# Three reorderings in a four-layer gated network: clears, a half-wise attention, turned expert rows

**Trace summary.** One profiled execution on the slowest core, in us unless ns is written; L12 is line 12 of the kernel. 1 busy time (PEld: TensorE's weight loads), 2 busy tenths in 40 slices (PEclk: granted clock), 3 DMA queues, 4 the chain that ended last, 5 costly groups with the idle time before them and its releaser, 6 DMA issues.

```text
span 932.7 us, 14641 instructions
## 1 busy us (share of the span) xinstructions
PE 730.4 (78%) x5332; PEld 503.7 (54%) x5332; DVE 552.8 (59%) x1280; ACT 372.7 (40%) x674; POOL 350.4 (38%) x373
## 2 busy tenths in 40 slices
PE   4997799993648788777788995196596549999997
PEld 2435464562535555555565784164255527778776
DVE  3796857337789999999647553665696550000004
ACT  3002023222369989898622232233374302221120
POOL 3751120463317767777500742440041044000124
PEclk9897899997778978997788998598697759999999
DMA  6311126897009999999920485500004114343413
GB/s 221 132 57 46 23 53 194 218 135 68 1 4 174 188 154 188 155 181 161 178 93 23 136 147 177 173 9 0 1 1 181 45 54 136 132 148 106 130 65 118
DMA packets 139443, 102.79 MB, mean 110 GB/s; under 512 B 109826, under 2 KB 124412, under 8 KB 137326
## 3 DMA queue, kind: packets, MB, share of 16 engines
q1 hardware_dynamic: 130472, 79.10, 35.1%
q0 software_dynamic: 7984, 22.16, 11.9%
q10 hardware_dynamic: 918, 0.62, 0.2%
HBM read 65.34 MB, written 11.33 MB: 82 GB/s over the span
## 4 chain that ended last, share of the span: by engine, by line
PE 33%; issue 13%; DVE 11%; POOL 4%; ACT 4%; DMA 3%; POOLq 0%; DVEq 0%; ACTq 0%
PE psum L2276 7%; PE psum L2296 5%; PE psum L1608 3%; DVE xnT L1399 2%; PE psum L214 2%; PE psum L1885 2%; ACT both L1292 2%; PE psum L1208 2%; PE psum L1623 1%; PE psum L2301 1%; POOL both L561 1%; DMA both<-both 1%; PE psum L614 1%; PE psum L628 1%; DMA both<-grouped_y_dram,idx 1%
## 5 line engine op out<-in xcount | busy, mean ns | idle before, releaser
L1399 DVE TENSOR_SCALAR_CACHE_REDUCE xnT<-psum,both 128x1024 bf16<-128x1024 f32 x128 | 157.9, 1281 | 16.1 <-PE psum L1208 15.9
L1119 POOL TENSOR_SCALAR both<-both 128x1024 f16<-128x1024 f32 x128 | 133.7, 1044 | 83.6 <-ACT both L1292 76.0
L1292 ACT ACTIVATE both<-psum,both 128x1024 f32<-128x1024 f32 x128 | 153.6, 1209 | 14.5 <-DVE xnT L1399 14.1
L1208 PE MATMUL psum<-both 128*128 128x512 bf16 x256 | 88.2, 432 | 31.7 <-ACT both L1292 26.9
L2373 DVE COPY both<-psum 128x256 f32<-128x256 f32 (+1 forms) x21 | 8.0, 381 | 130.5 <-PE psum L2296 120.2
L1229 PEld LDWEIGHTS psum<-both 128*128 128x128 f16 x1024 | 63.9, 99 | 28.3 <-issue 12.8
L2276 PE MATMUL psum<-both 128*128 128x320 f32 x256 | 75.4, 449 | 3.8 <-ACT both L549 3.8
L1229 PE MATMUL psum<-both 128*128 128x16 f16 x1024 | 68.5, 172 | 9.9 <-DVE xn L1408 6.9
L561 POOL DMA_INDIRECT both<-moe_y_dram,moe_idx_from x48 | 46.1, 960 | 75.0 <-DMA moe_y_dram<-both 49.2
L2337 ACT ACTIVATE both<-psum 128x320 f32<-128x320 f32 x64 | 28.0, 437 | 110.4 <-PE psum L2276 110.4
L1230 PE MATMUL psum<-both,minus_base 128*128 128x16 f16 x1024 | 66.9, 170 | 0.0
(11 more groups left out here) (379 smaller groups left out, 1543.3 us busy)
## 6 DMA issues: line engine op xcount, KB each, us to landing
both<-in_l_experts SPq DMA_DIRECT2D x50, 384.0 KB, 3.9
both<-in_l_experts SPq DMA_DIRECT2D x16, 1024.0 KB, 5.6
grouped_y_dram<-both SPq DMA_DIRECT2D x31, 128.0 KB
ctok<-in_ctx SPq DMA_DIRECT2D x2, 1024.0 KB, 8.3
both<-kpad_dram SPq DMA_DIRECT2D x1, 2048.0 KB, 8.1
moe_xn_dram<-xn POOLq DMA_DIRECT2D x4, 512.0 KB, 3.9
moe_y_dram<-both POOLq DMA_DIRECT2D x7, 256.0 KB, 5.1
both<-both SPq DMA_TRANSPOSE x96, 3.6
```

Of the source, the lines that this page charges most:

```text
L1119: nc.gpsimd.tensor_scalar(r2[n % RSLOTS2], e2[:, n % ESLOTS2, :], 255.0, HALF_BASE, ALU.mult, ALU.add).then_inc(sem("r2_ready"), 1)
L1208: last = nc.tensor.matmul(bank[2 * (n % SRING2) + half], qz2[:, h % 2, h // 2, t * P:(t + 1) * P], kT2[:, h // 2, half * 512:(half + 1) * ...
L1292: nc.scalar.activation(e2[:, n % ESLOTS2, :], scores_at(n), ACT.Exp, bias=bias2[:, n:n + 1], scale=s2[:, t * H2 + h:t * H2 + h + 1], accum ...
L1399: nc.vector.tensor_scalar(scaled2[n % 2], scores_at(n), ns2[:, t * H2 + h:t * H2 + h + 1], None, ALU.mult, ALU.min, accum_out=bias2[:, n:n ...
```

**Timings so far.**

| what | value |
| --- | --- |
| median of three runs | 931.1 us (930.13 to 933.47) |
| the profiled execution | 934.41 us, span 932.7 us, granted clock 0.871 |
| PE, DVE, ACT, POOL busy | 78%, 59%, 40%, 38% of the span |
| PE busy in 600 to 625 us, 800 to 932 us | 21.55 of 25 us, 125.03 of 132 us |

**Reference program.**

```python
# x, ctx: (8, 128, 256) f32; eight tiles of 128 rows
x = x + tanh(g_xattn[0]) * L0_xattn(ctx, ctx, layernorm(x))     # long convolution
x = x + tanh(g_ffn[0])   * L0_ffn(layernorm(x))                 # 32 experts, capacity, + shared
x = x + tanh(g_xattn[1]) * L1_xattn(layernorm(x), ctx)          # attention 2: 16 heads, quantised q, k, v
x = x + tanh(g_ffn[1])   * L1_ffn(layernorm(x))                 # 16 experts, top 2, grouped, + shared
x = x + tanh(g_xattn[2]) * L2_xattn(layernorm(x), mask, ctx, ctx)   # "attention 3"
x = x + tanh(g_ffn[2])   * L2_ffn(layernorm(x))                 # weights rounded to three values
x = x + tanh(g_xattn[3]) * L3_xattn(layernorm(x), ctx, mask)
x = x + tanh(g_ffn[3])   * L3_ffn(layernorm(x))                 # 8 experts, top 2, capacity 320 rows

def L2_xattn(x, ...):          # its keys and values are those of x; one head of 256
    Q = x @ Wq.T + bq; K = x @ Wk.T + bk; V = x @ Wv.T + bv
    return softmax(Q @ K.T / 16 + mask) @ V

def L3_ffn(x, Wg, w1, w2):     # dispatched: 8 experts x 320 rows of x
    h = relu(einsum('ecd,edf->ecf', dispatched, w1))
    expert_out = einsum('ecf,efd->ecd', h, w2)
    ...
```

**Modification.** In attention 2 Pool waits for all eight normalised tiles before the clear of qa2, and for both casts of the queries before the two clears of qz2. Ahead of attention 3, VectorE does the first half's layer norm at gathers 7 to 9 and not at 12 and 13; TensorE multiplies the first half's queries and keys between the transposes of the two halves, then the first half's values, and then the second half's; the values go to other PSUM banks, and ScalarE follows in the same order, with the second half's root after two of the first evacuations. In the last layer the second part of a group is turned after chunk 6 of 8 and not after chunk 7, and the eight experts wait for 1, 2, 2, 3, 4, 4, 5 and 5 turned groups, which are those that hold their rows, where they waited for 1, 2, 3, 4, 5, 5, 5 and 5.

```diff
@@ attention 2, Pool
             moe0.wait(pool, "added", NT * K0)
+            pool.wait_ge(sem("xn_ready"), NT * 3)
             nc.gpsimd.memset(qa2.rearrange("p t h r -> p (t h) r")[:, :, 3 * HD2:ROWS], 0.0).then_inc(sem("pads2_ready"), 1)
             pool.wait_ge(sem("pads2_ready"), 1)
+            pool.wait_ge(sem("qa2_ready"), 2)
             nc.gpsimd.memset(qz2_words[ROWS:P, 0], 0.0).then_inc(sem("pads2_ready"), 1)
             nc.gpsimd.memset(qz2_words[0:ROWS, 1], 0.0).then_inc(sem("pads2_ready"), 1)
@@ gathers ahead of attention 3, VectorE
-                if n == 12:
+                if n == 7:
+                    gam_vector(dve, seq)
+                if n == 8:
                     ln_begin(dve, seq, 4, 0)
-                if n == 13:
-                    gam_vector(dve, seq)
+                if n == 9:
                     ln_finish(dve, seq, 4, 0)
@@ attention 3, TensorE (queries_keys and values are the loops of before, for one half)
-            ln_tensor(pe, 4)
-            pe.wait_ge(sem("l2x_loaded"), L2X_LOADS)
-            for half in range(2):
...
-            for t in range(NT):
...
+            def first_half():
+                pe.wait_ge(sem("l2x_loaded"), L2X_LOADS)
+                queries_keys(0)
+
+            ln_tensor(pe, 4, first_half)
+            values(0)
+            queries_keys(1)
+            values(1)
             pe.wait_ge(sem("qk4_ready"), 8)
             pe.wait_ge(sem("v4_ready"), 4)
             attn4.tensor(pe)
@@ attention 3, ScalarE
-            ln_scalar(act, 4)
...
+            root(0)
+            evacuate_T(act, xnT, sem("xnT_blocks"), sem("xnT_ready"), turned(4), 0)
             act.wait_ge(sem("l2x_loaded"), L2X_LOADS)
...
+            queries_keys(0, 0)
+            root(1)
+            queries_keys(0, 1)
+            evacuate_T(act, xnT, sem("xnT_blocks"), sem("xnT_ready"), turned(4), 1)
+            values(0)
+            values(1)
+            queries_keys(1, 0)
+            queries_keys(1, 1)
+            values(2)
+            values(3)
@@ last layer
-        TURN7_AFTER = (4, FC7 - 1)
+        TURN7_AFTER = (4, FC7 - 2)
...
-                        moe7.wait(pe, "rowsT_ready", min(e + 1, len(moe7.groups)) * DC)
+                        moe7.wait(pe, "rowsT_ready", -(-(e + 1) * C7 // (4 * P)) * DC)
```

More of the change, by code:

```diff
@@ L1877, in l2x_tensor, with queries_keys @@
         def l2x_tensor(pe):
-            ln_tensor(pe, 4)
-            pe.wait_ge(sem("l2x_loaded"), L2X_LOADS)
-            for half in range(2):
+            def queries_keys(half):
                 pe.wait_ge(sem("xnT_ready"), 16 + 2 * half + 2)
@@ L1887, in l2x_tensor, with values @@
                         last.then_inc(sem("qk4_done"), 1)
-            for t in range(NT):
[L1889 to L1896, removed]
+            def values(half):
+                for t in range(4 * half, 4 * half + 4):
+                    if t % 2 == 0:
+                        pe.wait_ge(sem("qk4_ready"), 1 + t // 2)
+                    ps = bank[4 + t // 2][:, t % 2 * D:(t % 2 + 1) * D]
+                    nc.tensor.matmul(ps, first_row[:], bv4[:], start=True, stop=False)
+                    for c in range(DC):
+                        last = nc.tensor.matmul(ps, xnT[:, c, t * P:(t + 1) * P], wx4[:, 2, c, :], start=False, stop=(c == DC - 1))
+                    if t % 2:
+                        last.then_inc(sem("v4_done"), 1)
+            def first_half():
[5 more added lines that the diff above has]
+            values(1)
             pe.wait_ge(sem("qk4_ready"), 8)
@@ L1901, in l2x_scalar, with root, queries_keys, values @@
         def l2x_scalar(act):
-            ln_scalar(act, 4)
-            act.wait_ge(sem("l2x_loaded"), L2X_LOADS)
[L1904 to L1912, removed]
+            def root(part):
+                lo, hi = ln_parts(4)[part]
+                act.wait_ge(sem("var_ready"), ln_roots(4) + part + 1)
+                nc.scalar.activation(std[:, lo:hi], var_eps[:, lo:hi], ACT.Sqrt).then_inc(sem("std_ready"), 1)
+            def queries_keys(half, j):
+                for f in range(DC):
+                    act.wait_ge(sem("qk4_done"), 4 * half + 2 * j + f + 1)
+                    nc.scalar.activation((qT4, kT4)[j][:, f, half * 512:(half + 1) * 512], bank[4 - 4 * half + 2 * j + f], ACT.Identity,
+                                         bias=bqk4[:, j, f:f + 1]).then_inc(sem("qk4_ready"), 1)
+            def values(b):
+                act.wait_ge(sem("v4_done"), b + 1)
+                nc.scalar.copy(v4[:, 2 * b:2 * b + 2, :].rearrange("p t d -> p (t d)"), bank[4 + b]).then_inc(sem("v4_ready"), 1)
+            root(0)
+            evacuate_T(act, xnT, sem("xnT_blocks"), sem("xnT_ready"), turned(4), 0)
+            act.wait_ge(sem("l2x_loaded"), L2X_LOADS)
+            queries_keys(0, 0)
[8 more added lines that the diff above has]
+            values(3)
             attn4.scalar(act)
```

**After the run.** The kernel now needs 1.6% less time.

The changed kernel takes 916.4 us (median of four, 913.91 to 920.43), where the one before takes 930.6 (929.93 to 933.47): ratio 0.984, 95% interval 0.9814 to 0.9867, so 14.2 us less. Its profiled execution took 915.78 us with a span of 914.0 us and a granted clock of 0.882.

The account below looks back on a forecast made before the run. The prediction took TensorE's next work, in each of three reordered places, to be on the path that sets the end. 3 + 4 + 3.1, about 10 us off 931.1, gave 921.0 us, 8 in 10 between 916.5 and 926.5.

Parts of the forecast that it names:

- 3 us for the clears: Attention 2: with Pool's clears behind the normalised tiles, 4.6 us won, about 2 us given back; 3 us taken.
- 4 us for attention 3: Attention 3: the first half's queries and keys fill the wait for the second; end near 628.7, not 632.7.
- 3.1 us for the last layer: Layer 3: a copy of turned rows, stopping each of four experts 0.77 us, hides behind matmuls: 3.1 us gained.
- the query projection start 4.6 us sooner: Attention 2: ScalarE's copies of key pairs come first, so the query projection starts near 240.6, not 245.2.
- about 2 us are given back: Attention 2: if the two long clears, 7 us in all, hold up VectorE's query-pair copies, two wait, losing about 2 us.
- The forecast's analogy from the tiles to the copies: Attention 2: long clears might hold up eight 0.69 us query-pair copies as they held up four tiles (1.38 to 6.85 us).
- first products at about 601.6: Attention 3: normalised rows near 598, not 600.6, so the first half's queries and keys begin at about 601.6.
- The rival: Attention 2: clears block query-pair copies for 7 us, its loop loses 7 us more; little won in attention 3: near 934 us.

**Why the kernel got faster, and where the forecast was off.**

**Main cause.** Three waits of TensorE went away, each in its own stage: 4.3 us where Pool's clears no longer hold up the layer norm of attention 2 (40.0 to 35.7 us), 5.5 us where TensorE multiplies attention 3's first half while the second is still being normalised (53.7 to 48.2 us), and 4.0 us where four experts no longer wait for a copy of turned rows (four times 1.0). That is 13.8 of the 14.2 us measured. Each part made alone gave its stage the same gain. As whole kernels they took 5.9, 7.7 and 5.9 us less than the kernel before by their medians, together 19.5 us and so more than the 14.2 of all three; with intervals 5 to 6 us wide the split rests on the stages of the traces and not on these medians. The forecast was about 10 us, 921.0 with a range down to 916.5; the measured 916.4 lies just under it. Direction and places held, and all three terms of the sum were too small: 3 us for the clears (4.3 measured), 4 us for attention 3 (5.5) and 3.1 us for the last layer (4.0), together 3.7 us.

**The clears.** The forecast had the query projection start 4.6 us sooner (4.8 measured, from the last add), and this held; the stage kept 4.3 of it, as the projection then ran at a granted clock of 0.81 and not 0.84 and took 8.85 us and not 8.37. The step "about 2 us are given back", because the long clears would hold up VectorE's copies of query pairs as they had held up the tiles, failed (the sum took 3 us, where 4.6 less 2 is 2.6). The copies kept 0.69 us beside them. What a clear holds up depends on the operation: tensor_scalar from SBUF to SBUF waited for the end of a clear that had started before it (1.38 us became 6.85 in the kernel before, and 0.17 us became 1.18 beside the first, shorter clear; 0.20 us became 1.09 and 2.94 with the long clears moved to just after the first cast of the queries, which cost 3.6 us), while copies and adds that read PSUM, a reduction and a reciprocal did not. The Trainium skill, SBUF — State Buffer, section "Who interferes with whom", states that copy, cast and tensor_scalar in a two-port mode and GpSimd exclude each other for a whole instruction, and VectorE: DVE Perf Modes, section "Why PSUM operands drop a tier", that an operand in PSUM rules that mode out; both agree with these rows, in which a tensor_scalar of 1.38 us took 6.85 and a copy out of PSUM kept its 0.69 us. The forecast's analogy from the tiles to the copies left out both the operation and where its input lies. Which of the two spared the copies no run here separates, since no clear ran beside a copy or a cast from SBUF.

**Attention 3.** The forecast said 4 us: first products at about 601.6, then 27.1 us to the end of the values. The start of its count was the add of gather 7, which completes the first four tiles of x. Counted from that add the changed kernel did this: products 7.5 us after it (7.6 forecast), the second half's tiles ready as the first products end, scores 35.0 us after it, where it was 39.4. The failed term was the base: it was taken from gather 7's add at 594.04 in one profile, 11.3 us after the first add, where the other seven profiles have 9.1 to 10.2. With the old order the stage hardly depends on that landing (54.3 us with 11.3, 53.7 and 53.6 with 10.0 and 9.9), since it waits for the second half, whose adds fill VectorE; with the new one it starts there. On this reading one late landing hid 1.1 us of the gain (5.5 against 4.4). Both parts of the edit are needed: the order alone gave 2.7 us in the stage, the early norm alone nothing (TensorE idled 5.42 us instead), both 5.5. As a whole kernel the order alone took 4.6 to 8.8 us less, more than its stage shows; the cause of the rest stays open.

**The last layer.** The forecast took 3.1 us, four times the 0.77 us of idle time ahead of a product while TensorE waits for the copy of turned rows. The place was right and the copy is hidden, but the term was too small: the period of an expert fell from 19.49 to 18.49 us. The idle row starts at the modelled end of the transposes. From their start to the next product it took 1.37 us with the wait and 0.44 us without it, 0.93 us, and the matmuls behind it give the rest of the 1.0.

**The rival** that attention 2's loop of scores would become slower and cost some 7 us did not come about: its 128 reads of scores span 182.2 us before and 182.4 after.

**What to carry to other kernels.**

Ask of each VectorE operation beside a Pool clear whether it is a tensor_scalar with its data all in SBUF. Of the operations that ran beside clears here only such ones were held up, and even one of 64 elements a partition waited to the end of the clear. Size a wait by the period of a repeated block with and without it, not by the idle time in its row. When one profile's landing time enters a sum, check whether the old path depends on it at all: a first half that is prepared early pays only when its consumer no longer stands in line behind the second.

**What the runs showed of the hardware.**

VectorE and Pool hold each other up in both directions, and not with tensor_scalar and clears alone. Two stretches of the kernel before:

```profile
606.25 3.68 DVE L2008 TENSOR_SCALAR both<-both,igam 128x2048 f32<-128x2048 f32 x3
606.40 4.42 POOL L2181 MEMSET both<- 128x1024 bf16 x1 [9.44 <-DVE xn L171]
...
662.58 0.72 POOL L2173 TENSOR_TENSOR x<-x,both 128x256 f32<-128x256 f32 x1
662.70 0.63 DVE L1976 TENSOR_TENSOR both<-both 128x16 f32<-128x16 f32 x1
```

In the first, the clear starts 0.15 us after the first of three tensor_scalar. These keep 1.29 us each, and the clear lasts 4.42 us, to 0.9 us behind their end. So it went in three of the eight profiles; in the other five the same clear took 2.02 us, and the second and third tensor_scalar lasted 2.05 and 2.90 us instead. In the second, a subtraction of 16 elements a partition, with both inputs in SBUF, lasts until the Pool add beside it has ended, 0.63 us where its like (662.28) takes 0.17. This is so in all eight profiles. So what is true of the operations beside a clear need not be true beside a Pool operation that reads SBUF.

An untouched stretch takes one of two times. The last layer's router, 32 small matmuls, took 3.72 us in the kernel before, where the granted clock rose within it (from 0.50 to 1.00, at 739.4 us), and 6.83 us with the clears alone changed, where it stayed at 0.50 (1.2 GHz) from 727.6 to 746 us. TensorE's timeline of the one and of the other:

```profile
735.72 3.68 PE L214 MATMUL psum<-ident,xn 128*128 128x128 f32 x16 [5.27 <-DVE xn L171]
...
739.19 3.72 PE L1468 MATMUL psum<-rw,xnT 128*128 128x8 f32 x32
```

```profile
732.54 6.83 PE L1470 MATMUL psum<-rw,xnT 128*128 128x8 f32 x32
```

From the last root to the slot masks this made 18.3 to 18.7 us in four profiles and 21.4 to 21.5 in four others, with the same code. Together with layer 0, which ended between 228.2 and 234.2 us over the eight profiles, such stretches are larger than changes of 1 to 2 us, and medians of whole kernels did not separate these. What decides which of the two times comes was not tried. All three profiles with attention 3's new order on TensorE have the short one, and of the five with the old order only that of the kernel before; so it stays possible that the new order makes the short time more frequent, which would be a gain that its own stage does not show.
